# A 3x3 convolution by a minimal filter along the width, inside a fused window-attention block

### What does this kernel compute?

```python
xw = windows_of_8x8(x)                            # (-1, 64, 96)
xn = (xw - mu) / sqrt(var + 1e-5) * ln_w
q, k, v = heads(split(xn @ qkv_w.T + qkv_b))      # 4 heads of 16
attn = softmax(q @ k.T / 4 + bias)                # bias: small MLP of position differences
x = x + back_to_image((attn @ v) @ proj_w.T + proj_b)
a, b = split(conv1x1(x, cw1) + cb1)               # 96 -> 2 x 96 channels
y = a * sigmoid(b)
y = conv3x3(pad_edge(y), cw2) + cb2               # 96 -> 96 channels
return x + where(y >= 0, y, 0.1 * y)
```

### What was edited?

The second convolution is computed with the minimal filter F(2,3) along the width: from the padded row y, four planes of 48 columns (`y[2t]-y[2t+2]`, `y[2t+1]+y[2t+2]`, `y[2t+2]-y[2t+1]`, `y[2t+1]-y[2t+3]`) are formed, each is convolved over three rows with its own combination of the kernel's columns (28 matmuls of 384 columns for 42), and the even and odd output columns are put together from the four results. The differences are formed on VectorE (outer planes) and GpSimd (inner planes) and split into a high and a low part of 8 x 192 elements for 8 x 98. The convolution's bias enters on ScalarE, and the leaky function is one ScalarE instruction. The sums of the softmax are collected by 24 matmuls of 64 columns into 64 columns; VectorE takes reciprocals of 64 columns for 384, and two DMAs (out to DRAM and back) spread them. Banks, pipeline distances (`BEHIND`, longest 10 for 7), waits and the order of each engine's body are new.

```diff
+        v_low = sb("v_low", [C, PAIR, ROWS + 2, VW], F32)          # VW = 4 * 48
+        v_a = sb("v_a", [128, Y_SLOTS, ROWS + 2, VW], F32R)
-        BK_SUM, BK_PV = 4, 3
-        BK_CONV2 = (7, 0)
+        BK_SUM, BK_PV = 1, 3
+        BK_CONV2 = (2, 0, 6, 5)
...
+            def keep_reciprocals(turn, phase):                      # SyncE
...
+                sp.wait_ge(r_sum_done, s + 1)
+                if s >= PAIR:
+                    sp.wait_ge(o_n_done, s - PAIR + 1)
+                sp.dma_start(kept[s % PAIR], r_part[:, :]).then_inc(r_kept[s % PAIR], 16)
+            def spread_reciprocals(turn, phase):
...
+                rows = kept[s % PAIR].rearrange("(g z) q -> g (z q)", z=QD)[:, 0:NB * N]
+                sp.dma_start(r_sum[:, :, :], rows.unsqueeze(1).broadcast_to([8, QD, NB * N])).then_inc(r_sum_spread, 16)
...
-                nc.scalar.activation(positive[:, HALF * j:HALF * j + HALF], bank(BK_CONV2[j], ...), ACT.Relu, scale=0.9)
+                nc.scalar.activation(m1[:, :], bank(BK_CONV2[0], slice(0, C), slice(0, HALF)), ACT.Identity, bias=c2_b[:, 0:1])
+                nc.scalar.activation(leaky[:, :], o2[:, :], ACT.Prelu, alpha=0.1).then_inc(leaky_done, 1)
+                nc.scalar.activation(v_a[0:C, s % Y_SLOTS, 1:ROWS + 1, :], v[:, :, :], ACT.Copy).then_inc(v_h_done, 1)
...
-                nc.vector.reciprocal(r_sum[:, :], bank(BK_SUM, slice(0, 128), slice(0, HALF))).then_inc(r_sum_done, 1)
+                nc.vector.reciprocal(r_part[:, :], bank(BK_SUM, slice(0, 128), slice(0, N))).then_inc(r_sum_done, 1)
-                nc.vector.scalar_tensor_tensor(x2_s[:, cols], bank(BK_CONV2[j], ...), 0.1, x2_s[:, cols], ALU.mult, ALU.add)
+                nc.vector.tensor_tensor(of_plane(v, slice(0, PLANES, 3)),                             # outer_planes
+                                        y[:, :, 0:W].rearrange("p i (t e) -> p i e t", e=2),
+                                        y[:, :, 2:W + 2].rearrange("p i (t e) -> p i e t", e=2),
+                                        ALU.subtract).then_inc(v_outer_done, 1)
+                nc.vector.tensor_tensor(column(0), conv2_bank(1), m1[:, :], ALU.add)                  # even_part
+                nc.vector.tensor_tensor(column(0), conv2_bank(2), column(0), ALU.add)                 # even
+                nc.vector.tensor_tensor(column(1), m1[:, :], conv2_bank(2), ALU.subtract)             # odd_part
+                nc.vector.tensor_tensor(column(1), column(1), conv2_bank(3), ALU.subtract)            # odd
...
+                nc.gpsimd.tensor_tensor(inner[:, :, 1], y[:, :, 2:W + 2:2], y[:, :, 1:W + 1:2], ALU.add)
+                nc.gpsimd.tensor_tensor(inner[:, :, 2], y[:, :, 2:W + 2:2], y[:, :, 1:W + 1:2], ALU.subtract)
+                nc.gpsimd.tensor_tensor(v_low[:, s % PAIR, 1:ROWS + 1, :], v[:, :, :], v_a[0:C, ...].bitcast(F32), ALU.subtract)
+                nc.gpsimd.tensor_tensor(x2_s[:, :], x2_s[:, :], leaky[:, :], ALU.add).then_inc(add_done, 1)
...
+                for b in range(NB):                                                                   # sums
+                    for head in range(NH):
+                        at = 2 * N * (b % HB) + N * (head % 2)
+                        mm = nc.tensor.matmul(bank(BK_SUM, slice(32 * head, 32 * head + 32), slice(0, N)),
+                                              sum_cols[:, 2 * QD * b:2 * QD * b + 2 * QD], e_sb[:, b // HB, head // 2, at:at + N],
+                                              start=(b == 0), stop=(b == NB - 1))
...
+            def products(k, s):                                                                       # conv2, 7 for each plane
+                cols = slice(HALFW * k, HALFW * k + HALFW)
+                for w2, tile, n in ((w2_a, v_a, s % Y_SLOTS), (w2_b, v_b, s % PAIR)):
+                    for tap in range(3):
+                        yield w2[:, tap, k, :], tile[:, n, tap:tap + ROWS, cols]
+                yield w2_c[:, k, :], v_c[:, s % PAIR, 0:ROWS, cols]
```

More of the change, by code:

```diff
@@ L30 @@
 PADW = W + 2
+PLANES = 4
+HALFW = W // 2
+VW = PLANES * HALFW
 SLOTS = 4
+Y_SLOTS = 3
 PAIR = 2
@@ L72, in columns @@
             return [t[:, e - w:e] for e, w in zip(ends, widths)]
-        consts32 = sb("consts32", [128, 128 + 2 + 2 + 2 * QD], F32)
-        ident, entry, is_head, win_ones = columns(consts32, 128, 2, 2, 2 * QD)
+        consts32 = sb("consts32", [128, 128 + 2 + 2 + NB * 2 * QD], F32)
+        ident, entry, is_head, sum_cols = columns(consts32, 128, 2, 2, NB * 2 * QD)
         consts16 = sb("consts16", [128, 2 * N + 128 + 2 * N], F16)
@@ L83, in build @@
         c2_raw1 = sb("c2_raw1", [128, TAPS * C], F32)
-        c2_raw2 = sb("c2_raw2", [C + 1, 3 * C], F32)
+        c2_raw2 = sb("c2_raw2", [C, 3 * C], F32)
         w96 = sb("w96", [C, 2], F32)
-        proj_b, _ = columns(w96, 1, 1)
+        proj_b, c2_b = columns(w96, 1, 1)
         qkv_f = sb("qkv_f", [C + 1, 3 * FEAT], F32)
@@ L176, in build @@
-        LONGEST = 7
+        BK_T1, BK_T2 = (4, 6), (1, 4)
+        BK_Q, BK_K, BK_V = 3, 2, 0
+        BK_S, BK_ST = (0, 4), (0, 2)
+        BK_SUM, BK_PV = 1, 3
+        BK_PROJ = (5, 7)
+        BK_C1_B, BK_C1_A = (1, 7), (5, 7)
+        BK_CONV2 = (2, 0, 6, 5)
+        BK_MT = 6
+        BEHIND = dict(
+            ldx=0, T1=2, bn=3, aggr=3, var=3, rstd=2, shift=2, norm0=2, T2_0=3, xnh0=2, xnl0=4, norm1=2,
+            T2_1=3, xnh1=2, xnl1=4, QKh=4, QKl=4, V=4, qh=3, kh=3, ql=4, kl=5, khead=5, qheadh=3, qheadl=3,
+            vh=3, Sb0=4, St0=4, max0=5, STb0=4, STt0=4, exp0=4, Sb1=4, St1=4, max1=5, STb1=4, STt1=5, exp1=4,
+            MT=4, mc=3, mx=3, STd=5, SUM=5, PV=5, recip=5, rk=3, rs=3, on=6, oh=6, ol=6, projh=6, projl=6,
+            x2=7, x2h=5, x2l=5, C1b_0=6, C1a_0=7, gate0=5, y0=7, C1b_1=6, C1a_1=7, gate1=5, y1=7, side=7,
+            tA=7, tB=6, ya=6, ylow=6, halh=5, hall=6, stk=7, cv0=9, cv1=9, cv2=9, cv3=9, m1=8, u=10, oe=10,
+            w=10, oo=10, lr=8, add=8, st=8)
@@ L209, in build @@
         y_done = [sem("y_done0"), sem("y_done1")]
-        y_side_done, y_h_done, y_l_done = map(sem, "y_side_done y_h_done y_l_done".split())
+        y_side_done, v_outer_done, v_inner_done = map(sem, "y_side_done v_outer_done v_inner_done".split())
+        v_h_done, v_l_done = sem("v_h_done"), sem("v_l_done")
         halo_h_done, halo_l_done = sem("halo_h_done"), sem("halo_l_done")
-        y_a_full = [sem(f"y_a_full{i}") for i in range(SLOTS)]
-        stacked = [sem(f"stacked{i}") for i in range(SLOTS)]
+        v_a_full = [sem(f"v_a_full{i}") for i in range(Y_SLOTS)]
+        stacked = [sem(f"stacked{i}") for i in range(Y_SLOTS)]
         STACKS = 2 + 3
         B_LOADS, I_LOADS, W_LOADS = 3, 2, 8
[L216 to L219, removed]
+        conv2_done = [sem(f"conv2_done{i}") for i in range(PLANES)]
+        m1_done, even_part_done, even_done, odd_part_done, odd_done = map(
+            sem, "m1_done even_part_done even_done odd_part_done odd_done".split())
+        leaky_done, add_done, r_sum_spread = sem("leaky_done"), sem("add_done"), sem("r_sum_spread")
+        r_kept = [sem(f"r_kept{i}") for i in range(PAIR)]
+        kept = nc.dram_tensor("kept", (PAIR, 128, N), F32).ap()
         block = ctx.enter_context(nc.Block())
@@ L308, in _, with fill_halos @@
                              bias_rows[0:1, :].rearrange("a (n m) -> a n m", n=N)).then_inc(bias_spread, 16)
-            size = (ROWS + 2) * PADW
+            size = (ROWS + 2) * VW
             def flat(t, k, rows, first=0):
                 return t[rows, k].rearrange("p i w -> p (i w)").bitcast(F32)[:, first:size]
-            def fill_halos(turn, phase, behind, y_tile, slots, split, done):
-                q = strip(turn, phase, behind)
-                if not (there(q) or q == NSTRIP):
+            def fill_halos(s, v_tile, slots, split, done):
+                if not (there(s) or s == NSTRIP):
@@ L332, in fill_halos @@
[L332 to L342, removed]
+                here, above = s % slots, (s - 1) % slots
@@ new lines, in fill_halos, with halos_of_v_a @@
+                edge = s % STRIPS_PER_IMAGE == 0
+                rows = v_tile[0:C, :, :, :].bitcast(F32)
+                if there(s):
+                    sp.wait_ge(split, s + 1)
+                    sp.dma_start(rows[:, here, 0], rows[:, here, 1] if edge else rows[:, above, ROWS]).then_inc(done, 16)
+                if s > 0:
+                    sp.dma_start(rows[:, above, ROWS + 1], rows[:, above, ROWS] if edge else rows[:, here, 1]).then_inc(done, 16)
+            def halos_of_v_a(turn, phase):
+                fill_halos(strip(turn, phase, BEHIND["halh"]), v_a, Y_SLOTS, v_h_done, halo_h_done)
@@ L344, in stack, with halos_of_v_low @@
+            def halos_of_v_low(turn, phase):
+                fill_halos(strip(turn, phase, BEHIND["hall"]), v_low, PAIR, v_l_done, halo_l_done)
             def stack(turn, phase):
@@ L348, in stack @@
                     return
[L349 to L350 removed]
```

(166 more changed lines are left out.)

249 lines of the change are left out of this document (109 added, 140 removed).

### What did one profiled run look like?

How to read it: one execution, slowest core, us unless ns; L and a number is a source line. 1 busy time by engine, 2 the same in 40 slices (tenths; PEclk the granted TensorE clock), 3 DMA queues, 4 the chain that set the end, 5 groups by cost and what they waited for, 6 DMA issues and landing times.

```text
span 1851.7 us, 60316 instructions
## 1 busy us (share of the span) xinstructions
PE 1800.6 (97%) x25654; PEld 1429.6 (77%) x25654; DVE 1374.7 (74%) x3196; ACT 1034.7 (56%) x2219; POOL 815.4 (44%) x676
## 2 busy tenths in 40 slices
PE   5699999999999999999999999999999999999997
PEld 2478787878787878787877877787878787878776
DVE  5777777777777777777777777777777777777762
ACT  3556565656565656565656565656555555555551
POOL 1334444444444444444444444444444444444442
PEclk7899999999999999999999999999999999999999
DMA  3033434343434343434343434343434343434333
GB/s 96 14 99 87 106 87 107 87 106 87 107 87 106 87 106 87 106 87 106 87 107 88 105 87 106 88 105 87 106 89 105 88 105 89 105 89 105 87 100 100
DMA packets 105778, 175.14 MB, mean 95 GB/s; under 512 B 61763, under 2 KB 62214, under 8 KB 105382
## 3 DMA queue, kind: packets, MB, share of 16 engines
q1 hardware_dynamic: 105510, 171.29, 36.9%
HBM read 31.51 MB, written 28.31 MB: 32 GB/s over the span
## 4 chain that ended last, share of the span: by engine, by line
PE 94%; DVE 2%; DMA 1%; SPq 1%; ACT 1%; issue 0%; POOL 0%; POOLq 0%; DVEq 0%; ACTq 0%
PE psum L1161 39%; PE psum L976 8%; PE psum L933 6%; PE psum L1106 4%; PE psum L1059 4%; PE psum L1108 4%; PE psum L1107 4%; PE psum L1018 3%; PE psum L921 3%; PE psum L1072 3%; PE psum L906 2%; PE psum L993 2%; PE psum L1088 2%; PE psum L1089 2%; PE psum L1099 2%; PE psum L1046 1%
## 5 line engine op out<-in xcount | busy, mean ns | idle before, releaser
L1161 PE MATMUL psum<-y_a,w_a 128*96 128x384 f32 x1728 | 370.1, 350 | 3.2 <-DMA y_c<-y_low 2.8
L1161 PE MATMUL psum<-y_b,w_b 128*96 128x384 f32 x1728 | 339.6, 340 | 0.0
L823 POOL TENSOR_TENSOR rstd<-var_eps,neg_half 128x6 f32<-128x6 f32 x96 | 127.6, 1329 | 440.7 <-DVE var_eps L615 440.7
L674 DVE RECIPROCAL r_sum<-psum 128x384 f32<-128x384 f32 x96 | 245.5, 2557 | 87.7 <-PE psum L1059 87.7
L863 POOL TENSOR_TENSOR y_low<-y,y_a 96x784 f32<-96x784 f32 x96 | 150.7, 1570 | 362.6 <-ACT y_a L536 362.6
L1161 PEld LDWEIGHTS psum<-y_b,w_b 128*96 128x96 f32 x1728 | 279.4, 162 | 29.0
L1161 PEld LDWEIGHTS psum<-y_a,w_a 128*96 128x96 f32 x1728 | 265.6, 162 | 42.9 <-issue 3.8
L527 ACT ACTIVATE positive<-psum 96x384 f32<-96x384 f32 x192 | 93.6, 487 | 357.2 <-PE psum L1161 357.2
L876 POOL TENSOR_TENSOR x<-x,positive 96x384 f32<-96x384 f32 x192 | 191.2, 996 | 195.5 <-DVE x L756 195.5
L492 ACT ACTIVATE e_sb<-psum 128x768 f32<-128x768 f32 x192 | 145.2, 808 | 169.8 <-PE psum L1046 169.8
L756 DVE SCALAR_TENSOR_TENSOR x<-psum,x 96x384 f32<-96x384 f32 x192 | 105.7, 550 | 152.4 <-ACT positive L527 152.4
(11 more groups left out here) (110 smaller groups left out, 3844.1 us busy)
## 6 DMA issues: line engine op xcount, KB each, us to landing
y_b<-y_a SPq DMA_DIRECT2D x96, 367.5 KB, 4.8
x_in<-in_x SPq DMA_DIRECT2D x96, 288.0 KB, 3.7
out<-x SPq DMA_DIRECT2D x96, 288.0 KB, 2.5
y_a<-y_low SPq DMA_DIRECT2D x96, 122.5 KB, 4.8
y_b<-y_low SPq DMA_DIRECT2D x96, 122.5 KB, 4.3
y_c<-y_low SPq DMA_DIRECT2D x96, 122.5 KB, 4.0
y_c<-y_low SPq DMA_DIRECT2D x96, 122.4 KB, 3.7
y_c<-y_low SPq DMA_DIRECT2D x96, 122.2 KB, 3.6
```

The costliest lines, as they stand in the source:

```text
L674: nc.vector.reciprocal(r_sum[:, :], bank(BK_SUM, slice(0, 128), slice(0, HALF))).then_inc(r_sum_done, 1)
L1161: mm = nc.tensor.matmul(bank(BK_CONV2[j], slice(0, C), slice(0, HALF)), weights, rhs, start=(m == 0), stop=(m == 2 * TAPS + 2))
```

### What were the times without the change?

| | |
|---|---|
| median of three runs | 1857.21 us (1854.83 to 1858.17) |
| profiled execution, its own time | 1853.54 us |
| its span | 1851.7 us |
| mean granted TensorE clock | 0.989 |
| TensorE matmuls busy | 1800.6 us, 97% |
| VectorE busy | 1374.7 us, 74% |
| ScalarE busy | 1034.7 us, 56% |
| GpSimd busy | 815.4 us, 44% |
| DMA | 175.14 MB, mean 95 GB/s, 36.9% of 16 engines' time |
| chain that ended last | TensorE 94%; of it the second convolution's line, 39% of the span |

### Faster or slower?

Run time stayed within half a per cent, down by 0.29%.

The changed kernel takes 1851.25 us (median of 19 runs, 1843.17 to 1859.68) against 1857.03 us: a ratio of 0.9971, 95% interval 0.9957 to 0.9985. That is 6 us of the 207 us that were forecast.

What follows compares the result with a forecast made beforehand. TensorE was taken to bound the kernel: 1857 - 251 us of removed matmuls = 1606, plus 34 us of waits and 10 us of filling and draining = 1650 us. The range was 1605 to 1720 us.

Steps and rivals of the forecast that it cites:

- the sum: Whole kernel: perfect exchange 1606 us, plus 34 us of TensorE waits and 10 us of filling and draining, gives 1650 us.
- The matmuls that went: Second convolution on TensorE: 14 of 42 matmuls go, 0.187 us each, saving 2.6 us a strip.
- TensorE's perfect exchange: TensorE, whole kernel: 1857 us less the 251 us of removed matmuls gives 1606 us, 15.9 us a strip.
- The 24 short window sums: Window sums on TensorE: 24 short products with the same number of columns in all, priced at nothing.
- the forecast's 0.35 us of waits: TensorE sometimes waiting, with VectorE at 90% and banks passed more often: 0.35 us a strip, 34 us.
- VectorE as the engine that decides: VectorE decides how much saving is kept: from 14.3 to 14.4 us a strip, about 90% of a strip.
- GpSimd (12.6 us for about 12) and ScalarE (11.8 for 11.8): GpSimd rises from 8.5 to about 12 us a strip, ScalarE by about 1 on 10.8; both stay below 15.9.
- 10 us for filling and draining: Pipeline ends: one more strip of filling and draining, 10 us.
- The rival that the prediction named: Bank hand-over, doubled stacking transfers and reciprocals' round trip loop about 3 us a strip above 15.9: some 1900 us; slower 0.04.
- a gain of 251: Second convolution on TensorE: 2.6 us a strip saved by 14 fewer matmuls, 251 us over 96 strips.

### Why was the prediction wrong?

**The main cause of the outcome** is the DMA traffic that the change added, which the sum had no term for. This step failed: the doubled transfers stood in a rival, but in the sum they cost nothing, and all waiting of TensorE was 0.35 us a strip, put down to VectorE. Four planes of 48 columns are twice the data of one padded row of 98: the stacking copies went from 980 to 1848 KB a strip, and the DMA share (busy time of the 16 DMA engines) from 36.9% to 60.9%. The largest of these copies, from the page before and from the page after (KB each, us from issue to landing):

```profile
y_b<-y_a SPq DMA_DIRECT2D x96, 367.5 KB, 4.8
```

```profile
v_b<-v_a SPq DMA_DIRECT2D x96, 720.0 KB, 6.0
```

With nothing changed but the largest copy, cut from 720 to 7.5 KB so that most of its operand keeps the values of earlier strips, the changed kernel took 1724.0 us instead of 1851.3. So 127 of the 201 us between forecast and result hang on that one copy. The cut takes away more than the change had added to this copy, which was 367.5 KB before; all traffic together is then 224 MB, still more than the 171 MB before and less than the 293 MB of the changed kernel.

**How the traffic costs time.** Mostly through TensorE's supply of instructions. In the changed kernel TensorE stopped for 53 us between 150 and 1600 us with no semaphore to wait for, 32 times, and each time went on 1.26 to 1.71 us after a block of its instructions had landed; it waited 18 us more for VectorE, and its clock stood at the lower of its two levels for 85 us. The kernel before has none of these, and with the copy cut they fall to 8, 0.2 and 7 us. As an estimate from these numbers: at the lower level twelve matmuls took 2.06 us for 1.10, so that 78 us fewer at it are worth some 36 us; with 45 us fewer of stops and 18 us fewer of waits that makes 99 us, and the 80 strips of this stretch are 80 x (18.08 - 16.86) = 98 us shorter.

Traffic and instructions work together. With both rings of buffers opened (six x2 buffers for four, three of the low part for two), 4 wide matmuls a strip for the softmax's sums in place of 24 short ones (80 TensorE instructions fewer; all six blocks of a strip are then divided by the sums of the first) brought 76 us under the full traffic (1829.6 to 1754.0 us) but 13 us with the large copy cut (1720.6 to 1707.5). Read the other way, the full copy costs 109 us with the short sums and 46 us with the wide ones. The short sums in the kernel before, with its old traffic, cost 5 us.

The other way is the buffers: the copy of the low part into the first operand lands 6.3 us after its issue, 2.9 us with the large copy cut, and with the full traffic the residual starts 0.02 us after the store of four strips earlier has landed, 0.6 us with the copy cut. Opening both rings of buffers brought 22 us. How the blocks of instructions are held up is not shown by any run; the trace tells only that they land late. The Trainium skill, "DMA: Bandwidth & Descriptors", section "Queues, rings and completion order", says that each DMA engine takes turns between its queues packet by packet, which would make a block wait behind packets of the copies; no run here separates that from other ways.

**The matmuls that went: right.** 28 for 42 at 0.187 us each were to save 2.6 us a strip. In a strip without gaps the 28 take 5.25 us, for 7.84.

**TensorE's perfect exchange, 15.9 us a strip: too low.** It took the rest of a strip, 18.48 - 7.84 = 10.64 us, as unchanged. With the copy thin and the sums wide, when hardly a gap is left, a strip still takes 16.66 us, 11.4 of them outside the convolution. The 24 short window sums, priced at nothing, are not the reason: counted from their start to the next group's, they take 0.69 us for 0.67 in the kernel before, and 0.81 for 0.78 in the new order. Other groups take longer there (the score matmuls 1.71 us for 1.59, the first bias products 0.61 for 0.43); why is not shown. With the forecast's 0.35 us of waits, 16.25 us was 0.4 us short, 39 us in all.

**VectorE as the engine that decides: this step failed too.** It was to carry 14.4 us a strip, 90% of it, and to make TensorE wait. It carries 1299.1 / 96 = 13.5 us, and its busy share fell from 74% to 70%. GpSimd (12.6 us for about 12) and ScalarE (11.8 for 11.8) were priced well. The busy times were near, but the shares decided nothing. What counted of these engines was where one piece of work stands: GpSimd's low part lies between buffers that are waited for, and with half of it left out the kernel took 1817.7 us, 34 us less, though GpSimd is busy for only 66%.

**10 us for filling and draining: too little.** First and last reciprocal stand at these times in the kernel before and in the changed one (duration ns least, median, most; first and last start):

```profile
L674 DVE RECIPROCAL r_sum<-psum x96: 2556/2558/2558, 48.0 to 1805.8; 128x384 f32<-128x384 f32 x96
```

```profile
L709 DVE RECIPROCAL r_part<-psum x96: 545/558/560, 55.1 to 1772.8; 128x64 f32<-128x64 f32 x96
```

Outside the 95 periods lie 48.0 + (1851.7 - 1805.8) = 94 us before and 55.1 + (1848.6 - 1772.8) = 131 us after: 37 us.

**The sum over.** 1.83 us a strip more than the forecast's 16.25 gives 174 us over 95 periods, and the ends 27 us: 201 us, which is 1851 - 1650. The rival that the prediction named, a loop with the doubled stacking transfers in it that costs about 3 us a strip, pointed at the right transfers and got a chance of 4%; but the loop was the smaller part (22 us for opening both rings of buffers), and its price had nothing for instructions.

### What carries over to other kernels?

A transform that saves matmuls but doubles the data that is moved must be charged for the DMA share that it adds, even where no transfer stands on the chain before the change: here one copy of 720 KB a strip, 9 points of the DMA share, took back 127 us of a gain of 251. When TensorE goes through many short matmuls, look for idle time that ends on "issue" inside a group that has no wait, and for granted clock below 1 behind it; then test traffic and instruction count separately and together: here the two cost 122 us (1829.6 to 1707.5), the copy alone 46 and the short sums alone 13. A chain that moves back to one engine is no proof that the time is back: with more buffers (six for four and three for two) TensorE had 87% of the chain, and the kernel was still 109 us slower than with one copy thinned as well.

### What did the runs show that was not expected?

TensorE's instructions come by the same 16 DMA engines as the data (0.8% of their time on the page), and with much data they come late: at a DMA share of 61 to 63% TensorE ran out of them for 46 to 61 us in 1450 us, at 65% but with the wide sums for 22 us, at 52 to 53% for 8 us or less, and at 37% not once, though with more matmuls in the program. A stop of 2.46 us was followed by 6.8 us at half clock, in which twelve matmuls took 2.06 us for 1.10; a stop of 5.07 us went with 10.2 us, which began within it, and one of 2.19 us with none. GpSimd's first inner plane takes 1.62 us and its second, of the same shape, 0.82 us in the mean; the first starts together with VectorE's outer planes (0.95 us). That was not tried further.
